# Expert rows that carry their weights and are added into the output, in place of a final gather

### What is the reference?

```python
tw = jnp.take_along_axis(scores, topk_idx, axis=1)
tw = tw / (tw.sum(-1, keepdims=True) + 1e-20)
tw = (tw * SCALE).astype(xf.dtype)
combine = jnp.zeros((T, E), xf.dtype).at[jnp.arange(T)[:, None], topk_idx].add(tw)

def expert_step(acc, inp):
    gu, dn, c = inp
    g = xf @ gu[:I].T
    u = xf @ gu[I:].T
    o = jax.nn.silu(g) * u @ dn.T
    return (acc + c[:, None] * o, None)
...
x = x + attention(xn) + ffn(xn)     # ffn = routed + shared
```

### Which lines change?

`xs_d` gets rows of 272 values in place of 256: the token's row, its 6 weights, its 6 slots and its number. GpSimd writes these beside the row before the scatter. In the expert stage VectorE compares the 6 slots of each row with the row's own slot number, takes the weight that belongs to it, and makes the target row: the token, or one of 128 spare rows at the end of the output for an unused slot. ScalarE multiplies the result by the weight as it leaves PSUM. GpSimd adds each tile into the output with an indirect DMA that accumulates (`compute_op=ALU.add`), 416 in all. Since an accumulate reads its target and writes it later, two tiles that may share a token are ordered: a pair waits for the adds of the pair two before, and, by a table that the front makes, for the pair just before it and for its own first tile where a tile is the first of its expert or lies behind the last used one. The second tile's weight copy moves from GpSimd to ScalarE. The attention stage writes its part straight to the output, and `combine` is gone.

```diff
@@ -26,6 +26,8 @@
 SLOT_TILES = T * TOPK // P + E
 BIG = 3.0e38
 EPS = 1e-5
+XW = D + 16
+TOKC = D + 2 * TOPK
 
 
 def front(nc, x, gate_wT, gate_bias, tri, ident, tok_iota, xn_d, xs_d, tab_d, K):
...
@@ -343,6 +349,16 @@
             prep(nc.vector.tensor_copy(acc[:, 1 - a, 1:2], cnti[:, 0:1]))
             prep(nc.vector.tensor_scalar(acc[:, 1 - a, 0:1], acc[:, 1 - a, 1:2], -1.0, None, ALU.add))
             prep(nc.vector.tensor_scalar(ttab[:, 1, :], iota[:, 0:4], acc[:, 1 - a, 0:1], None, ALU.min))
+            prep(nc.vector.tensor_tensor(tcmp[:], ends[:, None, :].broadcast_to((P, 4, E)),
+                                         pairs[:, 0:4, None].broadcast_to((P, 4, E)), ALU.is_le))
+            prep(nc.vector.tensor_tensor(tcmp[:], tcmp[:], tiles[:, None, :].broadcast_to((P, 4, E)), ALU.mult))
+            prep(nc.vector.tensor_reduce(first[:], tcmp[:], AX.X, ALU.add))
+            prep(nc.vector.tensor_tensor(flag[:, 0, :], pairs[:, 0:4], first[:], ALU.is_le))
+            prep(nc.vector.tensor_scalar(flag[:, 1, :], pairs[:, 0:4], ends[:, E - 1:E], None, ALU.is_ge))
+            prep(nc.vector.tensor_tensor(flag[:, 0, :], flag[:, 0, :], flag[:, 1, :], ALU.max))
+            prep(nc.vector.tensor_tensor(flag[:, 1, 0:2], flag[:, 0, 0:2], flag[:, 0, 2:4], ALU.max))
+            prep(nc.vector.scalar_tensor_tensor(ttab[:, 2, 0:2], flag[:, 1, 0:2], 32.0, pairs[:, 4:6], ALU.mult, ALU.add))
+            prep(nc.vector.scalar_tensor_tensor(ttab[:, 2, 2:4], flag[:, 0, 2:4], 16.0, pairs[:, 6:8], ALU.mult, ALU.add))
             nc.vector.tensor_copy(ttabi[:], ttab[:]).then_inc(s_tt, 1)
 
             prep(nc.vector.tensor_tensor(slot[:], slot[:], base1[:, None, :].broadcast_to((P, NT, E)), ALU.add))
...
@@ -452,8 +482,10 @@
                     t = rows["pair"][j]
                     if later(s, R):
                         sp.wait_ge(s_xtr, s - R + 1)
+                        sp.wait_ge(s_wr, s - R + 1)
                         sp.sem_inc(s_pass, 1)
                     sp.dma_start(xrow[:, j], xs_v[bass.ds(t, 1)].rearrange("o p i n -> p (o i) n")).then_inc(s_xl[j], 16)
+            sp.dma_start(own[:], K.own_rows).then_inc(s_ow, 16)
             turns(sp, turn, begin)
 
         @block.tensor
...
@@ -513,28 +545,60 @@
                     ins.then_inc(s_y, 1)
             turns(pe, turn, begin)
 
+        def copied_weights(engine, at):
+            if at is None:
+                return None
+            return nc.values_load_multi_w_load_instructions(
+                K.tables[0:1, 0, bass.ds(2 * R * at, 2 * R)], engines=(engine,), min_val=0, max_val=(E - 1) * D,
+                skip_runtime_bounds_check_because="the table is clamped")[1]
+
         @block.gpsimd
         def _(pool):
             cols = {}
 
             def begin(g):
 
-                if not (isinstance(g, int) and g >= N // R):
-                    cols["v"] = nc.values_load_multi_w_load_instructions(
-                        K.tables[0:1, 0, bass.ds(2 * R * g, 2 * R)], engines=(mybir.EngineType.Pool,), min_val=0, max_val=(E - 1) * D,
-                        skip_runtime_bounds_check_because="the table is clamped")[1]
+                cols["v"] = copied_weights(mybir.EngineType.Pool, None if isinstance(g, int) and g >= N // R else g)
 
             def turn(s, g, j, has):
                 if has(0):
                     if later(s, R):
                         pool.wait_ge(s_gu, s - R + 1)
                         pool.sem_inc(s_pass_w, 1)
+                    nc.gpsimd.tensor_copy(wtile[:, j, 0], w_all[:, :, bass.ds(cols["v"][2 * j], 2 * I)]).then_inc(s_wt[0], 1)
+                if has(3):
+                    y, r, par = s - 3, (j - 3) % R, (j - 3) % 2
+                    before = pool.value_load(K.tables[0:1, 2, bass.ds(y, 1)], min_val=16, max_val=32 * N + 64)
+                    beside = pool.value_load(K.tables[0:1, 2, bass.ds(y + 2 * P, 1)], min_val=16, max_val=32 * N + 64)
+                    pool.wait_ge(s_wr, y + 1)
+                    pool.wait_ge(s_yr, y + 1)
+                    pool.wait_ge(s_ys[par], 16 * (y - par) + 16)
+                    pool.wait_ge(s_ys[1 - par], before)
+                    pool.sem_inc(s_pass_y, 1)
                     for i in range(2):
-                        nc.gpsimd.tensor_copy(wtile[:, j, i], w_all[:, :, bass.ds(cols["v"][2 * j + i], 2 * I)]).then_inc(s_wt[i], 1)
+                        if i == 1:
+                            pool.wait_ge(s_ys[par], beside)
+                            pool.sem_inc(s_pass_y, 1)
+                        nc.gpsimd.indirect_dma_start(out, bass.IndirectOffsetOnAxis(ap=desti[:, r, i:i + 1], axis=0),
+                                                     yrow[:, r, i, :], None, compute_op=ALU.add).then_inc(s_ys[par], 16)
+            pool.wait_ge(s_ow, 16)
+            nc.gpsimd.tensor_copy(sparei[:], own[:, 3:4]).then_inc(s_sp, 1)
+            pool.wait_ge(s_sp, 1)
+            for par in range(2):
+                nc.gpsimd.indirect_dma_start(spare_d[par], bass.IndirectOffsetOnAxis(ap=sparei[:, 0:1], axis=0),
+                                             own[:, 2:4], None).then_inc(s_ys[par], 16)
             turns(pool, turn, begin)
+            for par in range(2):
+                pool.wait_ge(s_ys[par], 16 * N + 16)
 
         @block.scalar
         def _(act):
+            cols = {}
+
+            def begin(g):
+
+                cols["v"] = copied_weights(mybir.EngineType.Activation, None if isinstance(g, int) and g >= N // R else g)
+
             def turn(s, g, j, has):
                 c = j % 2
                 if has(1):
...
@@ -543,23 +607,32 @@
                     if later(t, 2):
                         act.wait_ge(s_h, t - 1)
                     nc.scalar.activation(gate[:, d], psG[:, d, 0, :], ACT.Silu).then_inc(s_g, 1)
-                if has(3):
-                    y, r = s - 3, (j - 3) % R
-                    act.wait_ge(s_yr, y + 1)
-                    act.sem_inc(s_pass_y, 1)
-                    act.dma_start(y_v[bass.ds(y, 1)].rearrange("o p i n -> p (o i) n"), yrow[:, r]).then_inc(s_ys[r], 16)
                 if has(2):
                     t, d, r = s - 2, c, (j - 2) % R
                     act.wait_ge(s_y, t + 1)
+                    act.wait_ge(s_wr, t + 1)
                     if later(t, R):
-                        act.wait_ge(s_ys[r], 16 * (fills(g, j, 2) - 1))
-                    nc.scalar.copy(yrow[:, r].rearrange("p i n -> p (i n)"), psY[:, d, :]).then_inc(s_yr, 1)
-            turns(act, turn)
-            for j in range(R):
-                act.wait_ge(s_ys[j], 16 * (N // R))
+                        act.wait_ge(s_ys[d], 16 * (t - d - 2) + 16)
+                        act.sem_inc(s_pass_a, 1)
+                    for i in range(2):
+                        ins = nc.scalar.activation(yrow[:, r, i, :], psY[:, d, D * i:D * i + D], ACT.Copy, scale=wt[:, r, i:i + 1])
+                    ins.then_inc(s_yr, 1)
+                if has(0):
+                    if later(s, R):
+                        act.wait_ge(s_gu, s - R + 1)
+                        act.sem_inc(s_pass_a, 1)
+                    nc.scalar.copy(wtile[:, j, 1], w_all[:, :, bass.ds(cols["v"][2 * j + 1], 2 * I)]).then_inc(s_wt[1], 1)
+            turns(act, turn, begin)
 
         @block.vector
         def _(dve):
+            n = [0]
+
+            def step(ins):
+                n[0] += 1
+                ins.then_inc(s_wd, 1)
+                dve.wait_ge(s_wd, n[0])
+
             def turn(s, g, j, has):
                 c = j % 2
                 if has(0):
...
@@ -573,86 +646,26 @@
                     if later(t, 2):
                         dve.wait_ge(s_y, t - 1)
                     nc.vector.tensor_tensor(hT[:, d], gate[:, d], psG[:, d, 1, :], ALU.mult).then_inc(s_h, 1)
+                if has(1):
+                    t, d, r = s - 1, 1 - c, (j - 1) % R
+                    dve.wait_ge(s_xl[r], 16 * fills(g, j, 1))
+                    step(nc.vector.tensor_tensor(same[:], xrow[:, r, :, D + TOPK:TOKC], own[:, 0:2, None].broadcast_to((P, 2, TOPK)),
+                                                 ALU.is_equal))
+                    step(nc.vector.tensor_tensor(sameW[:], xrow[:, r, :, D:D + TOPK], same[:], ALU.mult))
+                    step(nc.vector.tensor_reduce(filled[:], same[:], AX.X, ALU.max))
+                    if later(t, R):
+                        dve.wait_ge(s_ys[d], 16 * (t - d - 2) + 16)
+                        dve.wait_ge(s_yr, t - R + 1)
+                    step(nc.vector.tensor_reduce(wt[:, r, :], sameW[:], AX.X, ALU.add))
+                    step(nc.vector.scalar_tensor_tensor(dest[:], xrow[:, r, :, TOKC], own[:, 2:3], filled[:], ALU.subtract, ALU.mult))
+                    step(nc.vector.tensor_scalar(own[:, 0:2], own[:, 0:2], float(2 * P), None, ALU.add))
+                    nc.vector.tensor_scalar(desti[:, r, :], dest[:], own[:, 2:3], None, ALU.add).then_inc(s_wr, 1)
+                    dve.wait_ge(s_wr, t + 1)
```

(106 more changed lines are left out.)

### Where does the old version spend its time?

One profiled execution on the slowest core, in us unless ns is written; L12 is line 12 of the kernel. 1 busy time (PEld: TensorE's weight loads), 2 busy tenths in 40 slices (PEclk: granted clock), 3 DMA queues, 4 the chain that ended last, 5 costly groups with the idle time before them and its releaser, 6 DMA issues. The chain is left out here.

```text
span 3968.6 us, 56774 instructions
## 1 busy us (share of the span) xinstructions
PE 2864.9 (72%) x17473; PEld 2219.3 (56%) x17474; DVE 1802.8 (45%) x6032; ACT 944.5 (24%) x2133; POOL 1036.4 (26%) x1303
## 2 busy tenths in 40 slices
PE   3508889889889888889988888885999999400000
PEld 3506666557567566567666566653999999400000
DVE  7775454444544544545444544541333333333333
ACT  1102323322322322332332332331333333100000
POOL 0025022022021021121121120100333333477776
PEclk9996777877877787787687787786999999755555
DMA  3116335335235235235235335323555555444444
GB/s 119 53 47 147 69 75 105 58 71 107 55 76 104 53 81 100 54 86 97 55 88 90 62 88 84 68 51 149 165 169 170 170 169 169 135 124 125 125 124 116
DMA packets 287401, 401.97 MB, mean 101 GB/s; under 512 B 37533, under 2 KB 211878, under 8 KB 287037
## 3 DMA queue, kind: packets, MB, share of 16 engines
q1 hardware_dynamic: 191835, 230.89, 28.5%
q0 software_dynamic: 38448, 102.82, 8.5%
q10 hardware_dynamic: 57010, 67.19, 4.8%
HBM read 227.75 MB, written 174.20 MB: 101 GB/s over the span
## 5 line engine op out<-in xcount | busy, mean ns | idle before, releaser
L915 POOL DMA_INDIRECT xs_d<-xnb,idx x384 | 369.9, 963 | 1785.1 <-DMA xnb<-xn_d 1662.4
L1396 DVE TENSOR_REDUCE m<-ps 128x1 f32<-128x512 f32 (+2 forms) x768 | 359.0, 507 | 461.9 <-PE ps L1021 454.4
L1016 PE MATMUL ps<-kst,qst 80*128 80x512 f32 (+3 forms) x1024 | 475.0, 494 | 116.3 <-DVE m L1396 103.6
L1040 PE MATMUL ps<-qst,kst 82*128 82x512 f32 (+3 forms) x1024 | 478.3, 501 | 30.9 <-ACT p1T L1221 19.7
L533 POOL COPY wtile<-w_gate_up 128x512 f32 x416 | 243.2, 614 | 663.3 <-PE psG L501 391.9
L630 POOL DMA_INDIRECT yk<-y_d,idx x384 | 372.4, 970 | 153.2 <-issue 97.5
L501 PE MATMUL psG<-xT,wtile 128*128 128x128 f32 x3328 | 406.8, 276 | 0.0
L970 PEld LDWEIGHTS psA<-kf,lod 128*128 128x128 f32 x2048 | 388.4, 297 | 3.9 <-DVE split L1333 2.9
L501 PEld LDWEIGHTS psG<-xT,wtile 128*128 128x128 f32 x3328 | 389.0, 192 | 0.4 <-DVE xT L569 0.3
L970 PE MATMUL psA<-kf,lod 128*128 128x16 f32 x2048 | 387.2, 345 | 2.1 <-DVE split L1333 2.1
L1221 ACT ACTIVATE p0T<-ps 128x512 f32<-128x512 f32 x256 | 150.7, 597 | 973.5 <-PE ps L1045 970.8
(11 more groups left out here) (167 smaller groups left out, 4068.4 us busy)
## 6 DMA issues: line engine op xcount, KB each, us to landing
xrow<-xs_d SPq DMA_DIRECT2D x208, 256.0 KB, 2.7
y_d<-yrow ACTq DMA_DIRECT2D x208, 256.0 KB, 2.1
qst<-q_split SPq DMA_DIRECT2D x128, 256.0 KB, 10.1
kst<-k_split SPq DMA_DIRECT2D x128, 256.0 KB, 11.7
k_split<-split SPq DMA_DIRECT2D x64, 256.0 KB, 2.3
q_split<-split SPq DMA_DIRECT2D x64, 256.0 KB, 2.2
xin<-in_x SPq DMA_DIRECT2D x16, 512.0 KB, 6.1
xn_d<-xnorm SPq DMA_DIRECT2D x16, 512.0 KB, 2.9
```

The costliest lines, as they stand in the source:

```text
L915: nc.gpsimd.indirect_dma_start(xs_d, bass.IndirectOffsetOnAxis(ap=idx[:, t, k:k + 1], axis=0), xnb[:, t, :], None).then_inc(s_sc, 16)
L1016: nc.tensor.matmul(ps1[:, j, at:at + n], qst[c][0:80, h, P * t:P * t + P], kst[c][0:80, h, 0:n], start=True, stop=False)
L1040: nc.tensor.matmul(ps2[:, j, at:at + n], kst[c][0:82, h, P * t:P * t + P], qst[c][0:82, h, P * t:S], start=True, stop=False)
L1396: ins = nc.vector.tensor_reduce(m[:, heads[0], t:t + 1], ps1[:, j, at:at + n], AX.X, ALU.max)
```

### How long did it take before?

| what | value |
|---|---|
| time, median of 3 | 3973.28 us (3967.99 to 3974.79) |
| time of the profiled execution | 3970.41 us |
| its span | 3968.6 us |
| TensorE busy | 2864.9 us (72%) |
| VectorE busy | 1802.8 us (45%) |
| ScalarE busy | 944.5 us (24%) |
| GpSimd busy | 1036.4 us (26%) |
| granted TensorE clock, mean over the span | 0.79 of full speed |
| DMA traffic | 401.97 MB, mean 101 GB/s |

### What was predicted before the run?

GpSimd was taken to bound the expert stage: 2774 + 832 (pairs) + 170 (boundaries) + 55 (padding) + 5 = 3836 us, so 3835 us was forecast, 3.5% faster, range 3720 to 3990 us.

### Did it help?

Run time went down by 3.0%.

The kernel takes 3850.89 us (median of 4 runs, 3847.39 to 3863.90) where the kernel before, timed beside it, takes 3972.65 us: a ratio of 0.9701, 95% interval 0.9677 to 0.9725, 3.0% faster. The profiled execution has a span of 3845.6 us, 123.0 us less than before.

The account below looks back on a forecast made before the run.

Parts of the forecast that it names:

- the 546 to 550 us of the gather stage: Last stage, 384 gathers bounded by GpSimd alone: it goes, about 550 us.
- A GpSimd turn of 4.0 us: Expert stage, GpSimd's work for one pair of tiles: sets the pace instead of TensorE, 208 x 4.0 = 832 us.
- 0.5 us for a first transfer after a wait: Expert stage, GpSimd's work per pair: about 0.5 us extra for the first indirect add after a wait.
- two register loads with their waits: Expert stage, GpSimd's work per pair: estimated at 0.4 us.
- seven more operations of VectorE: Expert stage, seven small VectorE operations a pair: said to fit beside GpSimd's work.
- the wait on the pair two before: Expert stage, second loop: (2.5 + 4 + 0.5) / 2 = 3.5 us a pair, just under GpSimd's 4.0.
- The estimate of 4 us for the landing of an add: Expert stage: an add must read its target too, so 4 us where a gather lands in 2.8 us.
- 170 us for the boundaries: Expert stage, 31 places where a new expert begins: 3.4 + 2 = 5.4 us each, 170 us in all.
- The wait on the own first tile: Expert stage, where a new expert begins: strikes in half of the pairs, 2 us in the 5.4 us sum.
- 55 us for eight padding pairs: End of expert stage: some 8 pairs of padding tiles wait at both places, about 7 us more each.
- 3 us for the front: Front of the kernel, before the expert stage: the change adds 3 us.
- The way to a slower kernel: Expert stage: accumulating transfer lands in 7 us, 5.0 us a pair, end about 4160 us; slower by over 0.2%: 0.12.

### Why was the prediction right?

The main cause of the outcome: the gather stage of 546 us is gone, and the expert stage grew from 647 to 1064 us because GpSimd, at 4.21 us a pair where TensorE had needed 3.09, now sets its pace, with 171 us on top for the order of the adds at expert boundaries and in the padding. Together: 1064 - 647 - 546 us, and a stage that starts 7 us later, make 122 us less, 3.0% of the time. (The 7 us are no more than runs with the same attention stage differ by.) Both parts of the growth were shown by runs. With the last weight copy taken from GpSimd as well the kernel took 3779.9 us, 68 us less, and with both copies on it 3921.5 us, 73 us more; with each tile added to rows of its own, so that no boundary wait is left, it took 3665.3 us, 183 us less.

The time forecast was 3835 us, 3.5% faster, in a range of 3720 to 3990; measured were 3850.9 us, 3.0% faster. Point by point:

- That the 546 to 550 us of the gather stage go, and that GpSimd and not TensorE sets the pace of the expert stage afterwards: right, as above. TensorE was busy 644 of 647 us of the stage before and 771 of 1064 us after, and it waited 138 times, 243.5 us in all, for GpSimd's copy. The 546 us are the stage's length as the timeline shows it; the 384 gathers at 1.26 us, which were given as its make-up, are 484 us, and the rest is the index copy and the pause before every six of them. As the whole stage went, this changed nothing.
- A GpSimd turn of 4.0 us, 832 us for 208 pairs: measured 4.21 us, 871.5 us for 207 turns. The sum came close through two errors that cancelled. The issue of an indirect transfer was taken over from the gathers (0.96 us and 0.30 us behind it), and with the accumulation it is 1.56 us: two of them are 1.2 us a turn more. Against it, 0.5 us for a first transfer after a wait and 0.4 us for two register loads with their waits were put in, and only 0.17 us shows between copy and add. With plain writes in place of the adds, which leaves the sum out, the issue was 0.97 us again, a turn 3.04 us and the kernel 3603.0 us. So the price of accumulating, which no row of before could show, was the term that was mis-sized. That the time came out near is luck here: with the right issue and the other terms left as they were, 208 times 1.2 us, about 250 us, would have come on top, and the forecast would have been near 4090 us, a slower kernel.
- That seven more operations of VectorE fit beside this: right. In the changed kernel they delayed its next copy by 94.8 us in 198 waits, but the time followed GpSimd's work up and down (73 us more, 68 us less) with them unchanged.
- That the wait on the pair two before stays just under GpSimd's pace (3.5 us against 4.0): right in its outcome. With no copy on GpSimd a turn fell to 3.72 us, which that wait would have forbidden had it been the limit at 4.21. The estimate of 4 us for the landing of an add stood against about 3.8 measured (3.7 to 4.0). The Trainium skill, in "DMA: Bandwidth & Descriptors", section "Anatomy of one DMA — SWDGE (gpsimd) path", gives a DMA issued from GpSimd about 2.0 us plus its bytes over 436 GB/s, an estimate of 2.3 us for the 128 KB of a tile; the gathers' 2.8 us and the adds' 3.8 us, counted from the start of the issue, are both longer, and here the measurements decide.
- 170 us for the boundaries, 5.4 us each: the turns show 130 us, 4.1 us for each of 32 places, the 31 boundaries and the first pair that waits for the padding. Too high: the wait on the pair before costs 2.3 us (the shortest such turns are 6.4 to 6.5 us in place of 4.2, their mean is 6.7) and not the 3.4 of the sum. The wait on the own first tile adds 2.7 us (4.5 to 4.7 us between the two adds in place of 1.87) at 17 boundaries, 1.5 us for each of the 31 where 2 were put in.
- 55 us for eight padding pairs: 41 us, 9.3 us a turn in place of 4.2.
- 3 us for the front: 2.6 us there in this profile, but the attention stage also ended later by 4.5 us more, and 12.7 us pass from the first add of the last pair to the end. Against the forecast's sum of 3836 us, the profiled 3845.6 us are made of turns 40 us longer in all, a first add 17 us and an end 8 us later than put in, and boundaries and padding 54 us cheaper. The 4.5 us need no cause in the change, whose rows of 1,088 instead of 1,024 bytes would be one: in the four experiments, all with these rows, the load of the expert weights behind the attention stage was issued between 2737.1 and 2744.0 us, and before the change at 2737.7.
- The way to a slower kernel, an add that lands in 7 us: did not happen, at 3.8 us.

The order of the adds is not optional. The Trainium skill, in "DMA: Bandwidth & Descriptors", section "Rules for kernel authors", states that an accumulate reads its destination and writes it later and that another one landing in between is lost, so that the earlier DMA's semaphore has to be waited for. No run here took the order away with shared rows, so no run shows the loss; the 171 us of longer turns are the price of the waits where experts meet and where the padding lies.

### What carries over to other kernels?

Moving a gather-and-add stage into accumulating scatters pays when the engine that issues them has idle time in the stage that takes them in: here GpSimd had 1.9 us of 3.09 us a pair, and the two adds with their pauses needed 3.7. The first copy was moved away with the change, which took 0.55 us off a turn, and so a pair grew by 1.1 us. The gain is the stage removed less the growth of the stage that takes the scatters in, and everything else that the issuing engine does in the loop is then worth moving, as the 68 us for the second copy showed. Price an accumulating transfer from a row of one, not of a gather or a scatter. Where adds must be ordered, count the boundaries and the padding: 31 boundaries and the padding pairs at the end cost as much here as 40 whole turns.

### What did the runs show of the hardware?

- An indirect transfer of 128 rows of 1 KB that accumulates kept GpSimd busy for 1.56 us, the same transfer as a plain write 0.97 us, and the gather 0.97 us in the mean. It made 96 more packets in GpSimd's queue for the same bytes (79,984 against 40,048 over the kernel).
- From the start of one add to the start of the next that waits for it passed 4.5 to 4.7 us in a pair; with plain writes 3.24 us.
- Whether 128 rows are added to rows scattered over the output or to 128 that follow each other made no difference to the pace: 4.21 us a pair in both.
- Two accumulating issues with nothing between them started 1.86 us apart, and a copy between two of them cost only 0.49 us, where 0.64 us of it show, as the pause before the next issue shrank from 0.30 to 0.17 us.
